# Order of the first eight heads in an attention stage: a burst of logits cut into tiles between mixtures

**Trace summary.** The page is one execution under the profiler, slowest core; times in us unless marked ns, Lnnn a source line. Parts: engine busy times, 40 slices in busy tenths (PEclk is TensorE's granted clock), DMA queues, the critical chain, the costliest instruction groups (busy, mean ns, idle before and its releaser), DMA issues.

```text
span 2121.2 us, 36066 instructions
## 1 busy us (share of the span) xinstructions
PE 2079.2 (98%) x13298; PEld 1947.0 (92%) x13298; DVE 1495.5 (71%) x3218; ACT 1127.4 (53%) x3017; POOL 874.4 (41%) x706
## 2 busy tenths in 40 slices
PE   8998999998999999999999999999999999999998
PEld 7976666697799999999999999999999999999997
DVE  8768888754467776766677777766676777776676
ACT  4565766524555555544555555554555555554464
POOL 0010000201455555554555555554455555555461
PEclk9999999999999999999999999999999999999999
DMA  5203998910211122111111122211111122211110
GB/s 139 100 10 124 324 325 307 318 62 4 89 64 64 64 94 95 67 64 64 64 64 64 64 80 97 79 64 64 64 64 64 64 67 103 86 64 64 61 46 25
DMA packets 89162, 201.16 MB, mean 95 GB/s; under 512 B 8196, under 2 KB 12580, under 8 KB 88985
## 3 DMA queue, kind: packets, MB, share of 16 engines
q1 hardware_dynamic: 86746, 196.28, 27.1%
q0 software_dynamic: 2240, 2.57, 0.5%
HBM read 196.31 MB, written 2.51 MB: 94 GB/s over the span
## 4 chain that ended last, share of the span: by engine, by line
PE 93%; DVE 4%; ACT 2%; DMA 0%; issue 0%; POOL 0%; SPq 0%; DVEq 0%; POOLq 0%; ACTq 0%
PE PS L54 83%; PE PS L53 5%; PE PS L57 4%; DVE JU L66 1%; DMA X<-in_x 0%; ACT HW L88 0%; DVE LW L60 0%; DVE SM L75 0%; DVE OHsx L68 0%; DVE SM L60 0%; ACT EE L88 0%; DVE ACC L60 0%; DVE JU L76 0%; DVE TL L75 0%; DVE M L75 0%
## 5 line engine op out<-in xcount | busy, mean ns | idle before, releaser
L54 PE MATMUL PS<-ZH,WS 128*128 128x314 f32 x4096 | 946.4, 311 | 0.0
L54 PEld LDWEIGHTS PS<-ZH,WS 128*128 128x128 f32 x4096 | 692.3, 189 | 0.0
L54 PE MATMUL PS<-ZL,WS 128*128 128x314 f32 x2048 | 626.1, 306 | 0.0
L60 DVE TENSOR_TENSOR ACC<-ACC,PS 128x314 f32<-128x314 f32 x1008 | 476.1, 477 | 196.9 <-PE PS L54 186.9
L54 PEld LDWEIGHTS PS<-ZL,WS 128*128 128x128 f32 x2048 | 387.7, 189 | 0.0
L60 POOL TENSOR_TENSOR WS<-RAW,WS 128x512 fp32r<-128x512 f32 x256 | 326.5, 1297 | 116.9 <-ACT WS L88 116.9
L60 POOL TENSOR_TENSOR ZS<-ZS,ZQ 128x628 f32<-128x628 f32 x128 | 198.4, 1550 | 230.6 <-ACT ZQ L88 230.4
L60 POOL TENSOR_TENSOR ML<-MF,MH 128x400 fp32r<-128x400 f32 x124 | 130.9, 1055 | 363.3 <-ACT MH L88 363.3
L88 ACT ACTIVATE ZH<-PS,g1T 128x628 fp32r<-128x628 f32 x128 | 100.5, 785 | 313.5 <-PE PS L54 313.5
L88 ACT ACTIVATE EE<-EE,SM 125x100 f32<-125x100 f32 x640 | 233.0, 376 | 0.1
L88 ACT ACTIVATE MF<-PS 128x400 f32<-128x400 f32 x128 | 64.7, 506 | 315.7 <-PE PS L53 315.7
(11 more groups left out here) (364 smaller groups left out, 3578.1 us busy)
## 6 DMA issues: line engine op xcount, KB each, us to landing
RAW<-in_L_ffn_wz_w SPq DMA_DIRECT2D x66, 1024.0 KB, 6.9
RAW<-in_L_ffn_w SPq DMA_DIRECT2D x64, 1024.0 KB, 6.5
RAW<-in_L_ffn_Wq_w SPq DMA_DIRECT2D x32, 1024.0 KB, 8.4
CB<-c_rows SPq DMA_DIRECT2D x32, 195.3 KB
RAW<-in_L_gnn_W SPq DMA_DIRECT2D x4, 1024.0 KB, 16.6
RAW<-in_L_ffn_Wkv_w SPq DMA_DIRECT2D x4, 1024.0 KB, 14.7
RAW<-in_L_ffn_Wk_T SPq DMA_DIRECT2D x2, 1024.0 KB
WB<-w_rows SPq DMA_DIRECT2D x6, 273.4 KB
```

The source lines that it names most:

```text
L54: return self.q.matmul(o, l, r, start=start, stop=stop)
L60: return Nothing() if self.q is None else self.q.tensor_tensor(out=o, in0=a, in1=b, op=op)
```

**Old kernel.**

| | before |
|---|---|
| median of 3 runs | 2118.35 us |
| profiled execution, its own time | 2123.01 us |
| its span | 2121.2 us |
| TensorE busy | 2079.2 us, 98% |
| VectorE busy | 1495.5 us, 71% |
| ScalarE busy | 1127.4 us, 53% |
| GpSimd busy | 874.4 us, 41% |
| granted TensorE clock, mean | 0.991 |

**Task.**

```python
w = silu(k @ aw1_w + aw1_b) @ aw2_w + aw2_b
w = (softmax(w, axis=-1) / s + softmax(w, axis=-2) / L) / 2
kc = einsum('bsd,bsl->bld', k, w).reshape(b, L, G, DQK)
vc = einsum('bsd,bsl->bld', v, w).reshape(b, L, G, DV)
qk = einsum('bsghd,blgd->bghsl', q, kc) * (1.0 / DQK ** 0.5)
att = softmax(qk, axis=-1)
z = einsum('bghsl,blgd->bsghd', att, vc).reshape(b, s, G * H * DV)
zn = _l2norm(z, G * H * DV) * wz_g1
h1 = silu(zn @ wz_w1 + wz_b1)
```

**Modification.** The loop starts at i = 8 instead of 3, and the turns that it no longer holds are written out for each engine in a new order. On TensorE the first burst's five tiles have `m_` of heads 4, 5 and 6 between and behind them; `values(2)`, `m_(7)`, the transposes of head 0, the bias rows and `values(3)` follow; the second burst's tiles stand between the `z_` and `attT` of heads 0 to 3. The other engines get matching orders; `burst` takes a list of tiles. No operation is added or removed.

```diff
-        FIRST, LAST = 3, NH + 7
+        FIRST, LAST = 8, NH + 7
...
@@ g_ffn1, GpSimd @@
             piece(0, 1, 0)
+            piece(0, 1, 1)
+            q.wait_ge(*kv_mm.of("K", 7))
+            q.fill(ZS[:, :], 0.0).then_inc(*z_sum.up("zero"))
+            piece(0, 1, 2)
+            piece(0, 1, 3)
+            for h in range(4, 8):
+                m_low(h)
+            z_(0)
+            piece(0, 2, 0)
+            z_(1)
+            piece(0, 2, 1)
+            piece(1, 0, 0)
+            piece(1, 0, 1)
+            z_(2)
+            piece(1, 0, 2)
+            piece(1, 0, 3)
+            m_low(8)
             for i in range(FIRST, LAST + 1):
...
@@ a_ffn1, ScalarE @@
             keys(1)
+            piece(0, 1, 1)
+            m_(4)
+            piece(0, 1, 2)
+            m_(5)
+            piece(0, 1, 3)
+            m_high(4)
+            softmax_exp(0)
+            m_high(5)
+            m_(6)
+            softmax_exp(1)
+            m_high(6)
+            values(2)
+            attT(0)
+            m_(7)
+            softmax_exp(2)
+            m_high(7)
+            bias_rows(1)
+            piece(0, 2, 0)
+            values(3)
+            z_(0)
+            softmax_exp(3)
+            attT(1)
+            z_(1)
+            piece(0, 2, 1)
+            piece(1, 0, 0)
+            piece(1, 0, 1)
+            attT(2)
+            z_(2)
+            piece(1, 0, 2)
+            piece(1, 0, 3)
+            attT(3)
+            m_(8)
+            m_high(8)
             for i in range(FIRST, LAST + 1):
...
@@ v_ffn1, VectorE @@
-            def burst(j):
+            def burst(j, ts_=range(T5)):
...
-                for t in range(T5):
+                for t in ts_:
...
-                q.wait_ge(*lg_v.of(j, "max", 4))
-                q.ts(mcol[j % 2], mcol[j % 2], SC, None, ALU.mult).then_inc(*lg_v.up(j, "neg"))
+                if ts_[-1] == 4:
+                    q.wait_ge(*lg_v.of(j, "max", 4))
+                    q.ts(mcol[j % 2], mcol[j % 2], SC, None, ALU.mult).then_inc(*lg_v.up(j, "neg"))
...
             first_low(3)
+            burst(0, (0, 1))
+            m_full(4)
+            burst(0, (2, 3))
+            m_full(5)
+            burst(0, (4,))
+            softmax_end(0)
+            m_full(6)
+            softmax_end(1)
+            keys(1)
+            values(2)
+            att_lo(0)
+            m_full(7)
+            softmax_end(2)
+            values(3)
+            z_(0)
+            burst(1, (0,))
+            softmax_end(3)
+            att_lo(1)
+            burst(1, (1,))
+            z_(1)
+            burst(1, (2,))
+            att_lo(2)
+            burst(1, (3,))
+            z_(2)
+            burst(1, (4,))
+            att_lo(3)
+            m_full(8)
             for i in range(FIRST, LAST + 1):
...
@@ pe_ffn1, TensorE @@
-            def burst(j):
+            def burst(j, ts_=range(T5)):
                 q.wait_ge(*low_of(4 * j + 3))
-                for t in range(T5):
+                for t in ts_:
...
             keys(7)
+            burst(0, (0, 1))
+            m_(4)
+            burst(0, (2, 3))
+            m_(5)
+            burst(0, (4,))
+            m_(6)
+            values(2)
+            m_(7)
+            attT(0)
+            bias_rows(1)
+            free[4] = kc_hi.of("rows", 1)
+            values(3)
+            z_(0)
+            burst(1, (0,))
+            attT(1)
+            burst(1, (1,))
+            z_(1)
+            burst(1, (2,))
+            attT(2)
+            burst(1, (3,))
+            z_(2)
+            burst(1, (4,))
+            attT(3)
+            m_(8)
             for i in range(FIRST, LAST + 1):
...
```

More of the change, by code:

```diff
@@ L2295, in at_bank @@
             return 6 if h in (1, 2, 3) else 2
-        def early(i):
-            return 4 < i < 8
         def burst_of(i):
@@ L2384, in g_ffn1 @@
             piece(0, 1, 0)
+            piece(0, 1, 1)
[15 more added lines that the diff above has]
+            m_low(8)
             for i in range(FIRST, LAST + 1):
-                if i == 5:
-                    q.wait_ge(*kv_mm.of("K", 7))
-                    q.fill(ZS[:, :], 0.0).then_inc(*z_sum.up("zero"))
                 h = head_of(i, 6)
@@ L2394, in g_ffn1 @@
                 r, part = (i - 6) // 2, (i - 6) % 2
-                if r == 0:
-                    piece(1, r, 2 * part)
-                    piece(1, r, 2 * part + 1)
                 if i + 1 < NH:
@@ L2551, in a_ffn1 @@
                     z_(h)
-                if early(i):
-                    attT(head_of(i, 5))
                 if i + 2 < NH:
@@ L2556, in a_ffn1 @@
                 r, part = (i - 6) // 2, (i - 6) % 2
-                if r == 0:
-                    piece(1, r, 2 * part)
-                    piece(1, r, 2 * part + 1)
                 h = head_of(i, 4)
-                if i == 4:
-                    softmax_exp(h)
                 if i + 1 < NH:
                     m_(i + 1)
-                if h is not None and i != 4:
+                if h is not None:
                     softmax_exp(h)
@@ L2568, in a_ffn1 @@
                     m_high(i + 1)
[L2569 to L2572, removed]
                 if i == LAST:
@@ L2575, in a_ffn1 @@
                 h = head_of(i, 5)
-                if h is not None and not early(i):
+                if h is not None:
                     attT(h)
-                if i == 4:
-                    values(3)
                 if 1 <= r < NH // 2:
@@ L2738, in v_ffn1 @@
                     z_(h)
[L2739 to L2742, removed]
                 if burst_of(i) is not None:
@@ L2759, in v_ffn1 @@
                     m_full(i + 1)
-                if i == 4:
-                    keys(1)
                 for a in todo[1:4]:
@@ L2783, in v_ffn1 @@
                 h = head_of(i, 4)
-                if h is not None and i != 4:
+                if h is not None:
                     softmax_end(h)
-                if i in (3, 4):
-                    values(i - 1)
                 for a in todo[7:]:
@@ L3005, in pe_ffn1 @@
                     m_(i + 1)
[L3006 to L3010, removed]
                 if i == LAST:
```

**Estimate beforehand.** TensorE was taken to set the end. Of 8.45 us on offer (4.35 idle, 4.1 clock), 1.15 us was left, a gain of 7.3 us: 2118.35 - 7.3 = 2111 us, range 2108.5 to 2116 us.

**Effect.** Run time stayed within half a per cent, down by 0.26%.

The change takes 2115.06 us (median of 10 runs, 2111.34 to 2118.67) against 2120.38 us of the kernel before (10 runs): ratio 0.9974, 95% interval 0.9962 to 0.9986, so 3 to 8 us faster. The forecast was 2111 us, range 2108.5 to 2116; it started from the median of three runs, 2118.35 us.

A forecast was written before the change was run, and what follows sets the result against it.

The forecast's parts named there:

- TensorE sets the end, and what it saves before the first wz product comes off the total nearly whole.: TensorE up to the first wz product at 586.85 us: never idle for long behind it, so savings before count nearly whole.
- At most 8.45 us are on offer: 4.35 us of idle time and 4.1 us of clock.: TensorE from head 4's mixture product to the first wz product, 42.3 us: only idle time and clock can be won, 8.45 us.
- Its clock term: TensorE from 560 to 580 us: busy time lost to granted clocks of 0.66 and 0.83, 4.1 us.
- Its idle time: TensorE over three windows of 10 us from 550 us: idle 1.23, 2.68 and 0.44 us, 4.35 us in all.
- The tiles of the second burst hide the chains.: Between transposes of heads 1 to 3 and z products: each chain of transpose, copy, remainder, z gets a tile; no separate size.
- With heads 4 to 6 in the first burst all of heads 4 to 7 is ready early.: First burst: products of heads 4 to 6 go in while VectorE empties its banks, readying heads 4 to 7; no separate size.
- ScalarE has the room.: ScalarE, busy 7.50 and 9.45 us in the two windows from 550 us but half idle before, can take the new order.
- Each of the transposes of heads 1 to 3 has a tile to hide behind, so about 1.0 us of waits and 0.15 us of clock are left.: Ahead of z of heads 1 to 3: tiles hide the chains, leaving about 1.0 us of waits and 0.15 us of clock.

The follow-up runs named there:

- second look: The changed kernel run once more with nothing altered, on the same chip as the kernel with the filled wait: 2113.93 us, one time; the stretch took 65.42 us.

**Why the prediction had the right side and put the gain too high.**

The main cause of the measured gain: the new order gives TensorE work of its own while the chains of the first heads run (transpose, copy on ScalarE, remainder on VectorE, then z, the product of attention and values), and less time is lost to its low clock. Over the stretch from the mixture product (`m_`, query weights times pooled keys) of head 0 to that of head 10 TensorE's idle time went from 4.7 to 2.4 us and the time lost to the low clock from 4.7 to 1.7 us in the profiled executions; the stretch went from 69.7 to 63.9 us, and the kernel from 2120.38 to 2115.06 us. The forecast of 2111 us is 4.1 us below that: 2.0 us because it started from 2118.35 us, the median of three runs, and 2.0 us because the gain was 5.3 us and not 7.3 us.

- *TensorE sets the end, and what it saves before the first wz product comes off the total nearly whole.* Held in the main. Behind 600 us it is busy without a gap until 2060 us in both traces, and behind the mixture of head 10 the spans have 1527.4 and 1527.6 us left. Of the 7.2 us saved by the first wz product 1.4 us went to slow wz products behind it. The 5.8 us of the stretch (4.3 us in a second look) answer to 5.3 us between the medians.
- *At most 8.45 us are on offer: 4.35 us of idle time and 4.1 us of clock.* Somewhat too low. Its clock term multiplies the busy time of windows of 10 us by their mean clock; in windows of 0.5 us the loss is 4.7 us. Its idle time leaves out 0.36 us ahead of the mixture of head 9, behind 580 us. That is some 9.5 us in all. With the wait ahead of z of head 3 taken away as well, the stretch took 8.1 us less than before, and TensorE still idled 1.1 us.
- *The tiles of the second burst hide the chains.* Held where a tile stands behind the transpose: z of head 2 starts without a wait, z of head 1 with 0.78 us. With the second burst put back in one piece behind the z products, z of heads 1 and 2 wait 1.99 and 2.21 us and only 2.1 us of the stretch are gained, and 2.8 us of the kernel's time.
- *With heads 4 to 6 in the first burst all of heads 4 to 7 is ready early.* Held: the second burst starts without a wait. With the mixture products of heads 4 to 7 behind the whole first burst, TensorE waits 2.01 us for head 7's remainder ahead of the second burst, and about 3.1 us of the stretch are gained, and 4.5 us of the kernel's time. By the traces each of the two parts alone (the mixtures among the first burst's tiles, the second burst's tiles between the z products) gives roughly half of the 5.8 us; the intervals of the times overlap, with each other and with that of the change, so which part is larger stays open.
- *ScalarE has the room.* Held: it is busy 9.29 of 10 us from 550 us, and the z of head 0 behind it starts without a wait.
- *Each of the transposes of heads 1 to 3 has a tile to hide behind, so about 1.0 us of waits and 0.15 us of clock are left.* This step failed. For head 3 it misread the order: the last tile stands ahead of its transpose, and behind the transpose comes only a mixture product of 1.07 us. VectorE, in order, moreover takes that tile's sum, maximum and scaling before head 3's remainder. So z of head 3 waits 1.56 us, with 0.78 us ahead of z of head 1: 2.34 us in place of 1.0 us. And behind the 1.56 us the clock falls to 1.2 GHz for some 3.5 us in one trace and 7 us in another, which costs 1.55 and 3.10 us in place of 0.15 us.

The two errors of size work against each other: with 9.5 us on offer, and idle time and low clock still costing 4.1 us in one trace of the change and 5.7 us in the other, it is in part luck that 2115.06 us lies inside the stated range.

That TensorE's idle time brings about the fall in the change is what the traces point to, and it is not settled. With eight unread products in place of the wait and all else as it was, z of head 3 started at the same distance from head 0's mixture (53.55 and 53.56 us), the clock stayed at 1.00, and the stretch took 62.35 us; the kernel took 2112.61 us. Without the wait (head 3's transposes, copy and remainder moved ahead) the stretch took 61.56 us, again at 1.00, and the kernel 2111.31 us. But each of these two was traced once, and in a third kernel that kept the 1.56 us wait (the change with the mixture products of heads 4 to 7 put back behind the first burst) no fall followed, so chance is not ruled out. The intervals of the ratios of the change and of both these kernels overlap (0.9962 to 0.9986, 0.996 to 0.9983 and 0.9942 to 0.9969). The granted clock, taken over whole executions, points the same way: its median is 0.993 in the ten runs of the change, and 0.995 in the ten with the wait filled and in the five without it.

The Trainium skill, "TensorE: Matmul & The Clock Gate", section "A second HAM failure mode: psum-queue depth-cycling", tells of a kernel in which TensorE idles briefly and often between groups of products and its clock swings between the two levels. These traces agree in part: behind the 1.56 us wait between two groups the granted clock fell to about 0.50 in both looks at the change, behind an equal wait in another kernel of this case it stayed at 1.00.

**What to carry to other kernels.**

Work that an engine can do while a chain runs must be issued between the chain's first and last step on that engine; ahead of the first step it hides nothing, so go through the order head by head. Look too at what an in-order engine has queued ahead of the chain's last step. One tile of 2.4 us did not cover the whole chain of head 1 either, as 0.78 us of wait were left. A wait on TensorE is to be priced with the clock that may fall behind it: behind the 1.56 us wait this cost as much as the wait in one execution, twice that in another, and nothing in a third.

**What the runs showed of the hardware.**

Eight products that nobody reads made the kernel no slower (2112.61 us against 2115.06 us): put into a 1.56 us wait, they left the start of the next product where it was, and the clock stayed up. In these single traces the stretch from the mixture of head 0 to that of head 10 was shorter by 1.6 us than in the first look at the change and by 3.1 us than in the second.

Not every such wait is followed by a fall. With the mixture products of heads 4 to 7 behind the whole first burst, z of head 3 waited 1.56 us too, and the mixture product behind it took 0.99 us, at a granted clock of 1.00; behind a wait of 2.01 us in the same execution the clock did fall, to 0.51. Early in that execution the clock stayed at 1.2 GHz for over 20 us in which TensorE was busy almost without a gap, and this cost 10.3 us (30.73 us against 20.41 us for the same products before); what set it off was not tried. Two of its windows (us, busy of PE, PEld, DVE, ACT, POOL, granted clock, DMA):

```profile
520.00:530.00 10.00, 10.00 (x45) 9.28 (x43) 2.69 (x5) 2.73 (x6) 0.00 (x0) 0.50 0.13 42
530.00:540.00 10.00, 10.00 (x37) 9.08 (x38) 1.63 (x3) 3.54 (x7) 1.95 (x2) 0.50 0.00 1
```
